# Two stages of a graph network: a row sum formed by TensorE instead of VectorE, and one stage's loops written out

**Profiler page.** How to read it: one execution, slowest core, us unless ns; L and a number is a source line. 1 busy time by engine, 2 the same in 40 slices (tenths; PEclk the granted TensorE clock), 3 DMA queues, 4 the chain that set the end, 5 groups by cost and what they waited for, 6 DMA issues and landing times. The chain is left out here.

```text
span 4130.7 us, 65141 instructions
## 1 busy us (share of the span) xinstructions
PE 2917.7 (71%) x12342; PEld 1678.3 (41%) x12342; DVE 3362.6 (81%) x9674; ACT 2200.5 (53%) x5796; POOL 2120.7 (51%) x2017
## 2 busy tenths in 40 slices
PE   4866745454557999359996225999979999418886
PEld 1255634333333444114442113555536666204443
DVE  6979979888887998668786886989866666779997
ACT  0058868888882322352221555777756666215554
POOL 5945557666636653017761003666645555006776
PEclk9977766767668999689998556999979999759998
DMA  2079977666662222479994885555546556313432
GB/s 55 3 209 309 310 238 232 215 211 212 210 181 68 73 68 47 125 218 275 279 276 143 219 246 125 142 141 143 141 130 201 194 195 196 96 33 111 115 112 85
DMA packets 635183, 679.61 MB, mean 165 GB/s; under 512 B 168900, under 2 KB 496158, under 8 KB 628580
## 3 DMA queue, kind: packets, MB, share of 16 engines
q1 hardware_dynamic: 587012, 575.17, 44.9%
q0 software_dynamic: 48000, 102.76, 11.4%
HBM read 385.35 MB, written 296.91 MB: 165 GB/s over the span
## 5 line engine op out<-in xcount | busy, mean ns | idle before, releaser
L1395 PE MATMUL r_pM<-r_masked,wr 128*128 128x512 f32 x1600 | 714.9, 597 | 12.9 <-DVE r_masked L1340 12.9
L1340 DVE SCALAR_TENSOR_TENSOR r_masked<-r_typ,r_hT 128x512 f32<-128x512 f32 x800 | 494.6, 689 | 102.5 <-ACT r_hT L1373 78.6
L1395 PEld LDWEIGHTS r_pM<-r_masked,wr 128*128 128x128 f32 x1600 | 295.8, 191 | 361.3 <-issue 295.4
L685 POOL DMA_INDIRECT q_rows<-nr,row_x x200 | 253.5, 1268 | 198.9 <-PE q_pT L600 138.9
L2407 POOL DMA_INDIRECT out<-o_base,o_at_o x200 | 266.5, 1332 | 134.3 <-issue 66.3
L1208 PE MATMUL e_pY<-ident,e_agg 128*128 128x128 f32 x400 | 130.7, 429 | 243.1 <-DVE e_agg L1072 199.5
L685 POOL DMA_INDIRECT r_xs<-h_tab,r_at_s x200 | 233.9, 1169 | 87.7 <-issue 46.9
L685 POOL DMA_INDIRECT e_zd<-xz,dst_c x200 | 197.3, 987 | 138.1 <-DVE e_x L1100 85.6
L685 POOL DMA_INDIRECT r_xs<-tab,r_at_s x200 | 221.2, 1106 | 87.8 <-issue 46.8
L600 PE MATMUL g_pT<-ident,g_hT 128*128 128x128 f32 x400 | 90.8, 367 | 229.6 <-ACT g_hT L1762 177.7
L685 POOL DMA_INDIRECT e_zs<-xz,src_c x200 | 210.4, 1052 | 71.0 <-issue 60.7
(11 more groups left out here) (418 smaller groups left out, 9020.1 us busy)
## 6 DMA issues: line engine op xcount, KB each, us to landing
xz<-na_xz SPq DMA_DIRECT2D x49, 1040.0 KB, 5.8
r_typ<-vec_s SPq DMA_DIRECT2D x100, 256.0 KB, 4.3
g_al<-alpha_s SPq DMA_DIRECT2D x100, 256.0 KB, 4.5
na_xz<-in_x SPq DMA_DIRECT2D x49, 512.0 KB, 7.0
tab<-na_x SPq DMA_DIRECT2D x49, 512.0 KB, 2.8
e_xin<-tab SPq DMA_DIRECT2D x49, 512.0 KB
hr<-e_hh SPq DMA_DIRECT2D x49, 512.0 KB, 3.2
nr<-e_n SPq DMA_DIRECT2D x49, 512.0 KB, 4.9
```

The costliest lines, as they stand in the source:

```text
L685: pool.indirect_dma_start(dest[:, j, :], None, table, bass.IndirectOffsetOnAxis(ap=index[:, j:j + 1], axis=0), element_offset=first).then_ ...
L1340: v.scalar_tensor_tensor(masked[:, r, :], typ[d.slot(4)][:, :], float(r), hT[d.slot(2)][:, :], ALU.is_equal, ALU.mult).then_inc(ev.mk, 1)
L1395: pe.matmul(pM[s][:, :], g.wr[:, layer * R_ + r, :], masked[:, r, :], start=(r == 0), stop=(r == R_ - 1)).then_inc(ev.mm, 1)
```

**Starting point.**

| | us |
|---|---|
| time, median of 3 runs | 4129.94 (4126.45 to 4135.21) |
| the profiled execution's own time | 4132.4 |
| its span | 4130.7 |
| scans of `layer0_edges` (L1072, 50 of them) start | 595.0 to 1214.8 |
| row sums of `aggregate_rows` (L1738, 50 of them) start | 2290.0 to 2511.2 |
| busy over the whole span: PE, DVE, ACT, POOL | 2917.7, 3362.6, 2200.5, 2120.7 |
| L1216, one product over 512 columns (two PE passes), at 918.62 | 1.02 |
| L1208 and L1209, 16 passes over 128 columns, start of the first to end of the last, at 913.23 | 3.78 |

**Task.**

```python
def _layernorm(x, axis=-1, eps=1e-05):
    m = jnp.mean(x, axis=axis, keepdims=True)
    v = jnp.var(x, axis=axis, keepdims=True)
    return (x - m) / jnp.sqrt(v + eps)
...
    h = jnp.maximum(_layernorm(x, axis=-1), 0.0)
    x = x + _L0_gnn_ref(h, edge_index, L0_gnn_W)      # normalised, tanh
    h = jnp.maximum(_layernorm(x, axis=-1), 0.0)
    x = x + _L1_gnn_ref(h, L1_gnn_W, ...)             # two rgat layers, below
    h = jnp.maximum(_layernorm(x, axis=-1), 0.0)
...
def _rgat_layer(h, src, dst, edge_type, W, q, k, b):
    ...
    alpha = _segment_softmax(logits, dst, n)
    agg = jax.ops.segment_sum(alpha[:, None] * out_j, dst, num_segments=n)
    return agg + b
```

**Change tried.** In `layer0_edges` the programs of VectorE, ScalarE and TensorE are written out turn by turn (SyncE's still loops). z moves to PSUM: TensorE forms it with two products per half pair, the identity times the x1 rows and the identity times the bias rows; statistics and relu read it there. Of the eight tiles of n, VectorE now norms six and ScalarE two (it was four and four). In `aggregate_rows` TensorE adds the x1 rows to the transposed messages in PSUM, with products in place of transposes; ScalarE copies the sum to SBUF; `rows` has four buffers instead of two, and the pipeline is one turn longer.

```diff
-        xin, z = (some(n, 2, [P, 2 * J, P]) for n in ("xin", "z"))
+        xin = some("xin", 2, [P, 2 * J, P])
...
+        z = [ctx.enter_context(nc.psum_tensor(f"e0_z{k}", [P, 2, HW], F32)) for k in range(2)]
+        z_tile = lambda p, j: z[p.slot(2)][:, j // J, j % J * P:(j % J + 1) * P]
         block = ctx.enter_context(nc.Block())
         MEMBERS = range(2)
+        BY_ACT = 2
...
-                    v.wait_ge(l_n[s], 16 * n1.uses(2) + 16)
-                    for m in MEMBERS:
-                        v.wait_ge(nd.hh, n1.back(2, m))
-                        v.tensor_tensor(z[s][:, of(m), :], xin[s][:, of(m), :], g.b1_rows[:, :].unsqueeze(1).broadcast_to([P, J, P]), ALU.add).then_inc(nd.z, 1)
                     v.wait_ge(nd.z, n1.now())
                     v.wait_ge(nd.nm, n1.one_back(1))
-                    pair_stats(v, c, g, lambda j: z[s][:, j, :], stz, mvz, nd.sz)
+                    pair_stats(v, c, g, lambda j: z_tile(n1, j), stz, mvz, nd.sz)
...
-                    normalise(v, hh[s][:, of(1), :], mvh[:, of(1), :], rh[:, of(1)], n_[s][:, of(1), :], nd.nn)
+                    for j in range(BY_ACT, 2 * J):
+                        last = v.tensor_scalar(n_[s][:, j, :], hh[s][:, j, :], mvh[:, j, 0:1], rh[:, j:j + 1], ALU.subtract, ALU.mult)
+                    last.then_inc(nd.nn, 1)
...
-            braid.sweep(v, turn, c)
+            braid.written_out(turn)
...
-                            last = a.activation(hh[s][:, j, :], z_rows[:, j, :], ACT.Relu, scale=rz[:, j:j + 1], bias=nm[:, j:j + 1])
+                            last = a.activation(hh[s][:, j, :], z_tile(n2, j), ACT.Relu, scale=rz[:, j:j + 1], bias=nm[:, j:j + 1])
...
-                    for j in range(J):
+                    for j in range(BY_ACT):
                         last = a.activation(n_[s][:, j, :], hh[s][:, j, :], ACT.Identity, scale=rh[:, j:j + 1], bias=nr[:, j:j + 1])
                     last.then_inc(nd.n0, 1)
-            braid.sweep(a, turn, c)
+            braid.written_out(turn)
...
+                n0 = pair(0)
+                if n0:
+                    s = n0.slot(2)
+                    pe.wait_ge(l_n[s], 16 * n0.uses(2) + 16)
+                    for m in MEMBERS:
+                        pe.wait_ge(nd.hh, n0.back(2, m))
+                        pe.matmul(z[s][:, m, :], g.ident[:, :], xin[s][:, of(m), :], start=True, stop=False)
+                        pe.matmul(z[s][:, m, :], g.ident[:, :], b1_four[:, :, :], start=False, stop=True).then_inc(nd.z, 1)
+            braid.written_out(turn)
...
-    line = Line(4, 8, 5)
+    line = Line(4, 8, 6)
...
-        rows, hh = some("rows", 2, [P, J, P]), some("hh", 2, [P, J, P])
+        rows, hh = some("rows", 4, [P, J, P]), some("hh", 2, [P, J, P])
...
-                    wait_alone(g, sp, ev.ro, b.back(4))
+                    wait_alone(g, sp, ev.tr, b.back(4))
...
-                b, d = at(2), at(3)
+                b, d = at(2), at(4)
...
-                    s, q = d.slot(2), d.slot(4)
-                    v.wait_ge(ev.tr, d.now())
-                    v.wait_ge(l_x[q], 16 * d.uses(4) + 16)
-                    v.wait_ge(ev.hh, d.back(2))
-                    if d.k >= 2:
-                        v.wait_ge(w_r[s], 16 * d.uses(2))
-                    v.tensor_tensor(rows[s][:, :, :], four(pT[s][:, :]), x1[q][:, :, :], ALU.add).then_inc(ev.ro, 1)
+                    s = d.slot(2)
                     v.wait_ge(ev.ro, d.now())
...
+                if f:
+                    q = f.slot(4)
+                    a.wait_ge(ev.tr, f.now())
+                    a.wait_ge(ev.hh, f.back(4))
+                    a.wait_ge(ev.st, f.back(4))
+                    if f.k >= 4:
+                        a.wait_ge(w_r[q], 16 * f.uses(4))
+                    a.activation(rows[q][:, :, :], four(pT[f.slot(2)][:, :]), ACT.Copy).then_inc(ev.ro, 1)
...
+                    pe.wait_ge(ev.ro, b.back(2))
+                    pe.wait_ge(l_x[q], 16 * b.uses(4) + 16)
                     pe.wait_ge(ev.hT, b.now())
-                    pe.wait_ge(ev.ro, b.back(2))
-                    transpose4(pe, g, pT[s], four(hT[s][:, :]), ev.tr)
+                    for j in range(J):
+                        cols = slice(j * P, (j + 1) * P)
+                        pe.matmul(pT[s][:, cols], g.ident[:, :], x1[q][:, j, :], start=True, stop=False)
+                        last = pe.matmul(pT[s][:, cols], hT[s][:, cols], g.ident[:, :], start=False, stop=True)
+                    last.then_inc(ev.tr, 1)
```

More of the change, by code:

```diff
@@ L659, in credit, with fixed, written_out @@
             eng.sem_inc(s, self.CREDIT)
+    def fixed(self, turn, t):
+        turn(lambda lag: Block(0, t - lag, self.unroll) if 0 <= t - lag < self.COUNT else None)
+    def written_out(self, turn):
+        for t in range(self.COUNT + self.lag):
+            self.fixed(turn, t)
     def sweep(self, eng, turn, *chains):
-        def fixed(t):
-            turn(lambda lag: Block(0, t - lag, self.unroll) if 0 <= t - lag < self.COUNT else None)
+        fixed = lambda t: self.fixed(turn, t)
         for t in range(self.head):
@@ L989, in layer0_edges @@
         nr = sb("nr", [P, J])
+        b1_four = sb("b1four", [P, J, P])
         bank = lambda n: ctx.enter_context(nc.psum_tensor("e0_" + n, [P, HW], F32))
         pS, pX, pY = bank("pS"), bank("pX"), [bank("pY0"), bank("pY1")]
+        z = [ctx.enter_context(nc.psum_tensor(f"e0_z{k}", [P, 2, HW], F32)) for k in range(2)]
+        z_tile = lambda p, j: z[p.slot(2)][:, j // J, j % J * P:(j % J + 1) * P]
         block = ctx.enter_context(nc.Block())
         MEMBERS = range(2)
+        BY_ACT = 2
         of = lambda m: slice(m * J, (m + 1) * J)
@@ L1051, in _ @@
             braid.credit(v, ed.sc, ed.ssw, ed.q, ed.x1, ed.sx, ed.yx, nd.sz, nd.nm, nd.sh, nd.nr, nd.nn)
-            braid.credit_pairs(v, nd.z)
+            v.tensor_copy(b1_four[:, :, :], g.b1_rows[:, :].unsqueeze(1).broadcast_to([P, J, P]))
             v.memset(agg[1][:, HW - 1:HW], 0.0).then_inc(s_0, 1)
             v.wait_ge(s_0, 1)
-            c = Chain(v, s_v, 4 * braid.unroll)
+            c = Chain(v, s_v)
             def turn(pair, edges):
@@ L1081, in turn @@
                 if n1:
-                    s = n1.slot(2)
-                    v.wait_ge(l_n[s], 16 * n1.uses(2) + 16)
-                    for m in MEMBERS:
-                        v.wait_ge(nd.hh, n1.back(2, m))
-                        v.tensor_tensor(z[s][:, of(m), :], xin[s][:, of(m), :], g.b1_rows[:, :].unsqueeze(1).broadcast_to([P, J, P]), ALU.add).then_inc(nd.z, 1)
                     v.wait_ge(nd.z, n1.now())
                     v.wait_ge(nd.nm, n1.one_back(1))
-                    pair_stats(v, c, g, lambda j: z[s][:, j, :], stz, mvz, nd.sz)
+                    pair_stats(v, c, g, lambda j: z_tile(n1, j), stz, mvz, nd.sz)
                 if n2:
@@ L1119, in _ @@
             a.preload_act_table_set("natural_log_exp_and_others")
-            c = Chain(a, s_a, 6 * braid.unroll)
+            c = Chain(a, s_a)
             braid.credit(a, ed.cp, ed.ss, ed.ri, ed.r2, ed.rx, ed.hx, ed.pe, nd.rz, nd.rh, nd.n0)
@@ L1139, in turn @@
                     s = n2.slot(4)
-                    z_rows = z[n2.slot(2)]
                     a.wait_ge(nd.nm, n2.one())
@@ L1197, in _ @@
             braid.credit(pe, ed.ti, ed.yy, ed.tx, ed.pq)
+            braid.credit_pairs(pe, nd.z)
+            pe.wait_ge(s_0, 1)
             def turn(pair, edges):
@@ L1221, in turn @@
                     transpose4(pe, g, pS, zs[s][:, :, 0:P], ed.ti)
-            braid.sweep(pe, turn)
+                n0 = pair(0)
[7 more added lines that the diff above has]
+            braid.written_out(turn)
 def relations(nc, g, layer):
@@ L1675, in aggregate_rows @@
     l_a, l_k, l_x = ([g.sem(f"g1_{n}{k}") for k in range(4)] for n in ("la", "lk", "lx"))
-    w_r, w_h = ([g.sem(f"g1_{n}{k}") for k in range(2)] for n in ("wr", "wh"))
+    w_r = [g.sem(f"g1_wr{k}") for k in range(4)]
+    w_h = [g.sem(f"g1_wh{k}") for k in range(2)]
     with ctx:
@@ L1702, in turn @@
                     wait_alone(g, sp, ev.ro, b.now())
-                    sp.dma_start(b.edge_rows(g.tab, N), rows[b.slot(2)][:, :, :]).then_inc(w_r[b.slot(2)], 16)
-                b = at(5)
+                    sp.dma_start(b.edge_rows(g.tab, N), rows[b.slot(4)][:, :, :]).then_inc(w_r[b.slot(4)], 16)
+                b = at(6)
                 if b:
@@ L1708, in _ @@
             line.sweep(sp, turn)
+            for k in range(4):
+                sp.wait_ge(w_r[k], 16 * len(range(k, line.COUNT, 4)))
             for k in range(2):
-                sp.wait_ge(w_r[k], 16 * len(range(k, line.COUNT, 2)))
                 sp.wait_ge(w_h[k], 16 * len(range(k, line.COUNT, 2)))
@@ L1714, in _ @@
         def _(v):
-            line.credit(v, ev.wt, ev.sc, ev.ro, ev.st, ev.nm)
+            line.credit(v, ev.wt, ev.sc, ev.st, ev.nm)
             v.memset(agg[1][:, HW - 1:HW], 0.0).then_inc(s_0, 1)
@@ L1731, in turn @@
                 if d:
```

(26 more changed lines are left out.)

**Estimate beforehand.** VectorE was taken to bound the first stage, the DMA engines' busy share to limit the second. Gains of 60 us (32 + 35 - 7) and 9 us (13 - 4) gave 4130 - 69 = 4061 us, between 4025 and 4105.

**Effect.** Run time went down by 2.7%.

| | before | after |
|---|---|---|
| time, median of 4 runs | 4132.29 us | 4020.32 us (4019.53 to 4024.81) |
| ratio, 95% interval | | 0.9733 (0.9716 to 0.9750) |
| scans of the first stage, first to last start (50) | 619.8 us | 551.7 us |
| scans of the second stage, first to last start (50) | 218.7 us | 176.9 us |
| their sum | 838.5 us | 728.6 us |

The kernel became 112 us faster. The two stages that the change touches account for 68.1 + 41.8 = 109.9 us of it.

What follows compares the result with a forecast made beforehand.

Steps and rivals of the forecast that it cites:

- the second stage can't go much below 4.1 us a block, since the DMA engines are 0.91 busy; I expect 4.25: Second stage: a block of 4.51 us times the DMA busy share 0.91 gives 4.1; expected 4.25, a gain of 13 us.
- the longer pipeline costs 4 us: Second stage: one turn more of pipeline takes 4 us from the 13 us gain, leaving 9 us.
- written out, the loops give back 32 us, about 3.2 us for each jump back: First stage, VectorE: idle time read as the four-turn loop's jump back, 3.2 us per round, about 32 us over ten rounds.
- VectorE's 0.72 us less per turn give 35 us, less 7 for side costs: First stage: VectorE loses two sums of 0.64 us, gains two n tiles of 0.28; 35 us over 49 turns, less 7.
- side costs: First stage: statistics out of PSUM, later x1 rows and a fuller TensorE may cost 0.15 us a turn, about 7 us.
- the added products fit TensorE's idle time: First stage: four products of about 1.0 us each, last in TensorE's turn, mostly fit its 5.2 us wait for the scan.
- The way to the other side: First stage: lower TensorE clock, added products 8 us a turn, 66 us lost, kernel near 4190; slower by over 0.2%: 0.07.
- 3.8 had been reckoned: Second stage: TensorE's 16 passes per block were claimed to take 3.8 us, as in the first stage, and still fit.
- the stages end in barriers, so both gains reach the end: End of both stages: barriers let both gains, together 69 us, reach the kernel's time, 4130 to 4061 us.

**Why the prediction was half right.**

The forecast was 4061 us, 69 us faster, and at least 4025; the kernel took 4020, 112 us faster. The direction held, the size did not. Of the 43 us that are missing, 33 lie in the second stage (9 forecast, 41.8 measured), where the DMA engines' busy share was read as a floor, and 8 in the first (60 forecast, 68.1 measured).

**The main cause of the measured time.** VectorE set both stages and was relieved in both; 109.9 of the 112 us lie there. In the first stage (68.1 us) a fetch of code at the loop's jump back went, 32.4 us, and about 0.6 us of VectorE's work per turn, 27.0 us; the other 8.7 us came with the written-out program, and their cause is open. In the second (41.8 us) the block lost VectorE's sum and its wait for a free buffer of rows: four buffers in place of two, alone in the kernel before, shortened the scans from 218.7 to 204.5 us. The whole new second stage, alone in the kernel before, shortened them to 178.4 us.

**Step: the second stage can't go much below 4.1 us a block, since the DMA engines are 0.91 busy; I expect 4.25.** This step failed. A block took 176.9 / 49 = 3.61 us. The scaling 4.51 x 0.91 took the busy share for work that can't be pressed together. It can: in the same stage, with the same transfers per block, the DMA engines were 0.91 busy at 246 GB/s before, 0.95 to 0.97 at 262 to 265 GB/s with four buffers alone, and 0.98 to 1.01 at 292 GB/s after. The rate rose by 292 / 246 - 1 = 19%, the share by some 10%. So a packet's busy time fell with the same bytes, and the share was no measure of what is left. The rate was the better reading, and the page of the kernel before showed 309 and 310 GB/s in other slices. With 246 GB/s of 310 the floor would have been 4.51 x 246 / 310 = 3.6 us, an estimate that takes the rate of other transfers for this stage's. The Trainium skill, page Perfetto Trace Analysis, section Identifying the Most-Contended Engine, says to judge DMA by HBM utilization instead of occupancy, since 16 DMA engines make occupancy misleading. The traces agree: at a share of 0.91 the block still fell from 4.46 to 3.61 us.

What VectorE's own rows would have given: per block 0.69 us of sum, and 10.5 / 44 = 0.24 us of wait before it, which hangs on the two buffers that the diff doubles. Together 0.93 us a block, 45 us in 49 blocks; 41.8 were measured. The prediction passed over that wait. The block would have been 4.46 - 0.93 = 3.53 us, about the 3.6 of the rate. Waits for DMA do stand in the stage now, 6.3 / 44 = 0.14 us a block on VectorE, so some limit is near. From the waits view of the kernel after, 2225 to 2385 us:

```profile
ACT g_hh L1796 <- DMA hr<-g_hh: 21.4, 24, 1.9
DVE g_wt L1744 <- DMA g_al<-alpha_s: 6.3, 9, 1.2
DVE g_wt L1744 <- issue: 4.2, 9, 0.5
```

VectorE is 42.6 and ScalarE 42.7 of 50 us busy. Whether the DMA engines or VectorE's work set the 3.61 us was not tried.

**Step: the longer pipeline costs 4 us.** It cost about 1: the last relu started 11.4 us behind the last scan before (2516.5 and 2505.1) and 12.6 us after (2401.1 and 2388.5). At the end of the stage no turn waits for the full length of a block.

**Step: written out, the loops give back 32 us, about 3.2 us for each jump back.** The size of the pause was read rightly, its nature not. There are nine jumps, not ten; and written out alone, with the old work, the scans fell by 41.1 us, from 619.8 to 578.7. Of these, 32.4 are the pause, and 8.7 are something else that the writing out saved, which the forecast did not have and no run here explains. And the pause is not the price of a jump. With the loops kept and the old work, 80 idle instructions ahead of VectorE's loop took it away: scans 587.4 us instead of 619.8, kernel 4094.56 instead of 4133.11. The packets on the instruction queue q14 in 400 us fell from 44 to 3. With z on TensorE and loops kept the pause was also gone (557.8 us); 20 idle instructions brought it back (583.0 us, 45 packets). So of the stage's 68.1 us, z and n alone would have brought 62.0 without writing anything out, by luck of where the loop came to lie; writing out on top gave 6.1.

**Step: VectorE's 0.72 us less per turn give 35 us, less 7 for side costs.** The result was right, the two terms less so. Without the pause on either side the change of work gave 578.7 - 551.7 = 27.0 us (both written out) and 587.4 - 557.8 = 29.6 us (both in loops), against the 28 forecast. By the rows the two sums were 29.6 / 23 = 1.29 us a turn, and the two tiles of n cost 1.73 - 1.12 = 0.61 more, so 0.68 us and not 0.72 were saved, 33 us in 49 turns. The 7 us of side costs were an allowance. The trace shows 3 of them, statistics out of PSUM at 0.06 us a turn, which makes 30 us; that the sum came out nearer still is in part luck.

**Step: the added products fit TensorE's idle time.** Right. They took 3.6 us a turn, last in TensorE's turn, as these lines of the kernel after show:

```profile
903.95 1.02 PE L1236 MATMUL e_z<-e_xin,ident 128*128 128x512 f32 x2
904.82 1.02 PE L1237 MATMUL e_z<-e_b1four,ident 128*128 128x512 f32 x2
905.67 1.02 PE L1236 MATMUL e_z<-e_xin,ident 128*128 128x512 f32 x2
906.53 1.02 PE L1237 MATMUL e_z<-e_b1four,ident 128*128 128x512 f32 x2
908.65 0.46 PE L1216 MATMUL e_pY<-ident,e_agg 128*128 128x128 f32 x2 [1.10 <-issue]
```

After them TensorE still idled 1.1 us. Its waiting for the late x1 rows came to 2.1 us in 300. The way to the other side, TensorE at the lower level, did not come: the granted clock was 0.93 of 2.4 GHz in this stage, up from 0.70. More work on TensorE made its old work cheaper too: a pass of its product with the scan's result took 432 ns on average before and 280 after. In the second stage the 16 passes that a block now has ran from 2302.02 to 2305.05 while the clock changed, and the next 16 took 2305.20 to 2307.26, about 2.1 us, where 3.8 had been reckoned.

**Step: the stages end in barriers, so both gains reach the end.** Right: 109.9 us in the two stages, 112 in the kernel.

**What to carry to other kernels.**

Read what a DMA-heavy stage can still do from its GB/s beside the best GB/s elsewhere in the trace, not from the busy share: here that gave 3.6 us a block, the share 4.1, and 3.61 was measured. When work leaves the engine that sets a stage, add the waits that stand right before that work and hang on the same buffers. When an engine pauses once per round of a loop, look at the instruction queue in the same stretch. Packets alone say little, as the written-out kernels have them without a pause. But if packets come in every round and both they and the pause go when idle instructions are put ahead of the loop, the pause is a fetch of code, and a small edit anywhere before the loop can bring or remove it. Then test each half of such a change alone, since both may seem to gain the same microseconds.

**What the runs showed of the hardware.**

A pause of up to 3.5 us at a jump back hung on the place of the loop in VectorE's program: 80 idle instructions removed it and shortened the scans by 32 us, 20 brought it into another kernel and lengthened them by 25. Among the kernels with loops, q14 had 43 to 45 instruction packets in 400 us with the pause and 3 without. Written out, there were 35 or 36 on q14 and 7 or 10 on a second queue, q8, and VectorE did not pause: code that is fetched while a program runs straight on cost it no wait that a trace shows. The Trainium skill, page Runtime: NRT & Kernel Launch, section Instruction fetch mechanics, has code held in two blocks of 16 KiB of 256 instructions and a taken branch outside them stalled by a fetch. The traces of four kernels agree with it. VectorE's loop body of 315 or 310 instructions is longer than one such block, and lies in two or in three of them by where it starts. Beside the kernel before, which paused, the body ended 12 instructions earlier in the one that did not, 8 later in the one that did again, and 80 later, starting 80 later too, in the other that did not. Which block boundary it was is not seen in a trace; the place was moved, not measured.

TensorE's granted clock changed with the work it was given in the second stage: it was 0.50 of 2.4 GHz, the lower level, where the engine worked 12.45 of 50 us before, and 0.93 and 0.86 where it worked 29.58 and 32.75 of 50 us after.

Not explained: between the last scan of the first stage and the first scan of the next aggregation, where no code was changed, 490.9 us passed in the kernel before, 485.6 after, and 484.0 to 499.7 in the six others. It varies without any change ahead of it too: 486.9 us with the new second stage alone, 499.7 with its four buffers alone. So a kernel's time and its stage's scans part by some us: the kernel with z on TensorE in loops gained 57 us in all and 62.0 in its stage, the one with four buffers 8 and 14.2.
